# Cross-attention and feed-forward layer in fp32: mask and row maximum of the scores in one VectorE operation per head, with an additive mask tile

## The chip, the cores and the metric

The kernel runs on one core of one Trainium2 chip. The time is the device time of one execution in microseconds (us). The kernel before has 1134.42 us as the median of three runs (1134.33 to 1135.5 us).

## The reference, cut to what matters

```python
# x: (2, 2048, 512), ctx: (2, 128, 512), mask: (2, 1, 2048, 128) int32; 16 heads of 32
def layer(x, ctx, mask):
    q, k, v = heads(layernorm(x), Wq, bq), heads(ctx, Wk, bk), heads(ctx, Wv, bv)
    scores = einsum('bhqd,bhkd->bhqk', q, k) / sqrt(32)
    scores = where(mask == 0, -1e9, scores)
    weights = softmax(scores, axis=-1)
    x = x + einsum('bhqk,bhkd->bhqd', weights, v) @ Wo.T + bo
    h = relu(layernorm(x) @ W1 + b1)          # 512 -> 2048
    return x + h @ W2 + b2                    # 2048 -> 512
```

The mask is one row of 128 keys for each token, the same for all 16 heads. The change touches only the step from `scores` to the softmax: masking, the row maximum, and the sign in which the masked scores are stored.

## The kernel before, in words

The 4096 tokens are worked in eight blocks of 512 (`NB`), each of four tiles of 128 tokens, the two batches in turn. The kernel has two stages. The attention stage goes over all blocks and writes the sum `x2` to DRAM; the feed-forward stage then goes over them again. Products are done as three fp32r matmuls of split operands (`three`, L450: low by high, high by low, high by high, lines L452, L453, L454), 128x512 each.

**Units.** An attention block has 16 units (`UNITS`), unit u being head group c = u // 4 (four heads) and token tile t = u % 4. Every engine has its own program, in order, with a step for each unit, and semaphores between them:

- PE (L551): `scores(u)` into one of two PSUM banks (`S_BANK`, L480), which may be written again once unit u-2 has given it free (`masked`); `turn(u-3)` (L489), four transposes of the probabilities; then the steps of other products that a table written out by hand (`STEPS`, L64) puts in this slot: "q" and "q0" (query projection), "x" (transposes of the normalised input), "o" (output projection); and `p_v` (L498) in slots 3, 7, 11 and 15.
- VectorE (L849): `copy_predicated` of the scores from PSUM into `sc` where the mask is set (L860; `sc` was filled with -1e9 before), in slots 0 to 3 bn_stats of the next input, `invert(u-1)` (L843, reciprocal of the row sums, which waits for ScalarE's exponentials of unit u-1), then `tensor_reduce` of the maximum, negated (L867), then `late(u-1)` (L825: the low halves of what ScalarE took out of PSUM, and sums), and in slots 6 to 9 `normalise` (L757).
- ScalarE (L707): `pT_out(u-3)`, then `exps(u)` (L678), four activations of 128x128 with the bias `neg_max` and a row sum as accumulator output, then the high halves `x_hi`, `q_hi`, `oT_out`.
- GpSimd (L999): `scale(u-1)` (L947, the probabilities by the inverse row sums), `fill(t)` (L944: the 128x512 memset of `sc[:, t]`, in slots 13, 14, 15 of a block and 0 of the next), `rstds` in slot 5, `add_bias` in slots 1, 4, 7, 8.
- SyncE (L368) issues the transfers, the mask of the next block (256 KB) at the start of a block, after the previous block's last `masked`.

`copy_predicated` works as follows:

```python
dve.copy_predicated(sc[:, t], mask_sb[:, blk.b, t, :].unsqueeze(1).to_broadcast([P, 4, KEYS]),
                    S_BANK[u % 2][:, :].rearrange("p (h k) -> p h k", k=KEYS)).then_inc(masked, 1)
```

**The start.** SyncE issues x, the context, `wk`, `wq`, the mask, `wv` and so on in this order (L345 to L352). GpSimd sets `minus_half`, `eps`, `ident` and `kbd_hi`, fills the four tiles of `sc` (L976), makes the inverse standard deviations (`rstds(1)`, L978), sets `kbd_lo` to zero (L979), then waits for `wq` and splits its last two quarters (L993 to L995, semaphore `wq_split`), and then makes `kbd_hi` of head group 1 (L997). PE does 52 transposes of `ident` as a warm-up (L529), four "x" jobs, `k_product(0)` and `(1)`, then waits for `wq_ready` and for `wq_split` (L544, L545), and does the first "q0" job (L547) and `k_product(2)`; the first unit of block 0 follows. ScalarE copies `kbd_hi` of group 0 only after `kbd_lo` is zero (`made`, L700). VectorE normalises four tiles of x (L806), takes the low halves, splits two quarters of `wq` (L811) and makes the low half of the keys, `kbd_low(0)` (L796, L815).

**The end of the stage.** PE begins with `up(0, 0)` and `up(0, 1)` of the feed-forward once `masked` has reached UNITS * NB - 1 and UNITS * NB (L631, L635).

Of the kernel before, what the change touches and what calls it, by code (L numbers as in the profile page):

```python
# [33 lines left out]
ALU = mybir.AluOpType  # L34
ACT = mybir.ActivationFunctionType
AX = mybir.AxisListType

P = 128
# [3 lines left out]
KEYS = 128  # L42
# [4 lines left out]
TILES = BLOCK // P  # L47
NB = B * S // BLOCK
# [9 lines left out]
MASKED = -1000000000.0  # L58
# [99 lines left out]
def wait(eng, sem, value):  # L158

    if not isinstance(value, int) or value > 0:  # L160
        eng.wait_ge(sem, value)


def build(nc, x, ctxT, mask, wqT, bq, wkT, bk, wvT, bv, woT, bo, w1, b1, w2, b2, x2_dram, out):
    ctx = ExitStack()
    with ctx:
# [57 lines left out]
        pT = sb("pT", [P, 2, 4, BLOCK])  # L224
        mask_sb = sb("mask_sb", [P, 2, TILES, KEYS], I32)
        end_a = top[0]
# [21 lines left out]
        def sem(name):  # L248
            return ctx.enter_context(nc.semaphore(name))
# [30 lines left out]
        masked = sem("masked")  # L280
# [12 lines left out]
        passed = sem("passed")  # L293

# [3 lines left out]
        filled = sem("filled")  # L298
# [44 lines left out]
        def _(sp):  # L343
# [24 lines left out]
            def attention(blk):  # L368
# [12 lines left out]
                if not blk.last:  # L381

                    wait(sp, masked, blk.at(UNITS))
                    sp.dma_start(mask_sb[:, 1 - b], mask_v[1 - b, blk.i + b]).then_inc(in_mask[1 - b], 16)
# [64 lines left out]
        def _(pe):  # L449
# [30 lines left out]
            def scores(blk, u):  # L480
                c, t = divmod(u, TILES)
                wait(pe, masked, blk.at(UNITS, u - 1))
                if t == 0:
                    pe.wait_ge(job_out, blk.q_ready(c))
                tok = slice(t * P, (t + 1) * P)
                three(S_BANK[u % 2][:, :], qT_hi[:, c % 2, tok], qT_lo[:, c % 2, tok],
                      kbd_hi[:, blk.batch, c, :], kbd_lo[:, blk.batch, c, :], True, True).then_inc(scored, 1)
# [143 lines left out]
            pe.wait_ge(masked, UNITS * NB - 1)  # L631
# [3 lines left out]
            pe.wait_ge(masked, UNITS * NB)  # L635
# [15 lines left out]
        def _(act):  # L651
# [26 lines left out]
            def exps(blk, u):  # L678
                t = u % TILES
                act.wait_ge(maxed, blk.at(UNITS, u + 1))  # L680
                wait(act, turned, blk.at(UNITS, u - 3))
                for j in range(4):
                    last = act.activation(pr[:, t, j, :], sc[:, t, j, :], ACT.Exp, bias=neg_max[:, t, j:j + 1],  # L683
                                          accum_out=row_sum[:, t, j:j + 1])
                last.then_inc(exped, 1)
# [60 lines left out]
        def _(dve):  # L746
# [102 lines left out]
            def attention(blk):  # L849
                for u in range(UNITS):  # L850
# [3 lines left out]
                    if c == 0:  # L854
                        dve.wait_ge(filled, blk.at(TILES, t + 1))
                    if u == 0:
                        dve.wait_ge(in_mask[blk.b], blk.i * 16 + 16)
                    dve.sem_inc(passed, 1)

                    dve.copy_predicated(sc[:, t], mask_sb[:, blk.b, t, :].unsqueeze(1).to_broadcast([P, 4, KEYS]),  # L860
                                        S_BANK[u % 2][:, :].rearrange("p (h k) -> p h k", k=KEYS)).then_inc(masked, 1)
# [4 lines left out]
                    dve.wait_ge(masked, blk.at(UNITS, u + 1))  # L866
                    dve.tensor_reduce(neg_max[:, t, :], sc[:, t], AX.X, ALU.max, negate=True).then_inc(maxed, 1)  # L867
# [58 lines left out]
        def _(pool):  # L926
# [17 lines left out]
            def fill(t):  # L944
                pool.memset(sc[:, t], MASKED).then_inc(filled, 1)  # L945

# [29 lines left out]
            for t in range(TILES):  # L976
                fill(t)
            rstds(1)  # L978
            pool.memset(kbd_lo[:].bitcast(F32), 0.0).then_inc(made, 1)  # L979
# [19 lines left out]
            def attention(blk):  # L999
                for u in range(UNITS):  # L1000
# [18 lines left out]
                    if u > UNITS - TILES and not blk.last:  # L1019
                        fill(u - 1 - (UNITS - TILES))  # L1020
                    if u == 0 and not blk.first:
                        fill(TILES - 1)
# [64 lines left out]
```

## Time and profile before

| | |
|---|---|
| runs | 1134.33, 1134.42, 1135.5 us; median 1134.42 us |
| profiled execution | span 1131.3 us from its first to its last instruction, 3.1 us under the median; no time of its own was listed |
| PE | busy 1113.0 us (98%) |
| VectorE (DVE) | busy 567.2 us (50%) |
| ScalarE (ACT) | busy 430.9 us (38%) |
| GpSimd (POOL) | busy 343.1 us (30%) |
| attention stage | from about 23.6 us (first scores) to about 405 us, 48 us a block |

The profile is one execution with every instruction's start and duration. Instructions of an engine are pipelined: a row's duration runs until its result is written, and the next instruction of the engine can start before that. So what an instruction costs its engine is read from start to start. PE is matrix multiplication, PEld its weight load; an idle time before an instruction is shown in square brackets with what ended it.

### The profile page before, as it was taken

The numbers are of one execution on the slowest core, as the hardware profiler recorded it, in microseconds if no ns is written. First come the engines' busy times: TensorE is split into PE (matmuls) and PEld (weight loads), VectorE is DVE, ScalarE is ACT, GpSimd is POOL, SyncE is SP. The second block draws the span as 40 slices with busy tenths as digits, with TensorE's granted clock in tenths as the row PEclk, the third lists the DMA queues.
The fourth block names the chain that finished last, engine by engine and source line by source line (L and its number), as shares of the span: only waits on it lengthen the run. The fifth ranks groups of instructions, "written<-read, shape, count | busy, mean of one in ns | idle before, by whom it ended". The sixth has DMA issues, their size and how long they took to land.

```text
span 1131.3 us, 16504 instructions
## 1 busy us (share of the span) xinstructions
PE 1113.0 (98%) x5348; PEld 891.2 (79%) x5348; DVE 567.2 (50%) x1048; ACT 430.9 (38%) x1415; POOL 343.1 (30%) x354
## 2 busy tenths in 40 slices
PE   8999999999999999999999999999999999999998
PEld 7667777777777778888888888888888888888887
DVE  6988888787887843343234224224224224224222
ACT  3798888788788841111111111111111111111110
POOL 5665545455464679912002002002002001000100
PEclk9999999999999999999999999999999999999999
DMA  9012121221214235211002003003003003001000
GB/s 325 12 37 75 55 96 53 90 74 47 84 48 140 94 98 182 75 49 63 1 19 93 0 0 111 0 0 111 0 0 111 0 0 111 0 0 62 14 1 37
DMA packets 46184, 67.00 MB, mean 59 GB/s; under 512 B 4272, under 2 KB 17072, under 8 KB 46128
## 3 DMA queue, kind: packets, MB, share of 16 engines
q1 hardware_dynamic: 45696, 66.34, 17.5%
q8 instruction: 23, 0.38, 0.1%
q14 instruction: 33, 0.27, 0.1%
q10 hardware_dynamic: 432, 0.01, 0.0%
HBM read 49.56 MB, written 16.78 MB: 59 GB/s over the span
## 4 chain that ended last, share of the span: by engine, by line
PE 78%; issue 7%; POOL 6%; DVE 5%; ACT 3%; DMA 0%; POOLq 0%; DVEq 0%; ACTq 0%
PE bank L452 24%; PE bank L454 24%; PE bank L453 24%; POOL pr L951 4%; ACT pr L683 2%; PE bank L495 2%; PE bank L467 2%; PE bank L508 1%; POOL res L942 1%; DVE neg_max L867 1%; DVE sc L860 1%; DVE xn L759 1%; POOL sc L945 0%; DVE stats L749 0%; ACT pT L675 0%
## 5 line engine op out<-in xcount | busy, mean ns | idle before, releaser
L733 ACT ACTIVATE h_raw<-bank,b_col 128x512 f32<-128x512 f32 x128 | 88.3, 691 | 592.7 <-PE bank L454 592.7
L886 DVE CAST h_hi<-h_raw 128x512 fp32r<-128x512 f32 x128 | 63.8, 499 | 456.3 <-ACT h_raw L733 456.3
L683 ACT ACTIVATE pr<-sc,neg_max 128x128 f32<-128x128 f32 x512 | 200.7, 399 | 49.9 <-DVE neg_max L867 49.9
L452 PE MATMUL bank<-w_chunk,h_lo 128*128 128x512 f32 x512 | 200.5, 392 | 0.0
L454 PE MATMUL bank<-w_chunk,h_hi 128*128 128x512 f32 x512 | 199.4, 389 | 0.0
L452 PE MATMUL bank<-xT_hi,w_chunk 128*128 128x512 f32 x512 | 199.4, 389 | 0.0
L454 PE MATMUL bank<-xT_hi,w_chunk 128*128 128x512 f32 x512 | 199.2, 389 | 0.0
L453 PE MATMUL bank<-w_chunk,h_hi 128*128 128x512 f32 x512 | 199.2, 389 | 0.0
L453 PE MATMUL bank<-xT_lo,w_chunk 128*128 128x512 f32 x512 | 199.2, 389 | 0.0
L951 POOL TENSOR_TENSOR pr<-pr,row_inv 128x512 f32<-128x512 f32 x128 | 133.4, 1042 | 174.6 <-DVE row_inv L847 174.3
L942 POOL TENSOR_TENSOR res<-res,b_row 128x512 f32<-128x512 f32 x32 | 45.5, 1453 | 403.8 <-DMA res<-x_between 403.7
L860 DVE COPY_PREDICATED sc<-mask_sb,bank 128x512 f32<-128x512 int32 x128 | 95.5, 746 | 46.6 <-PE bank L454 40.4
L454 PEld LDWEIGHTS bank<-w_chunk,h_hi 128*128 128x128 f32 x512 | 96.1, 188 | 20.1
L454 PEld LDWEIGHTS bank<-xT_hi,w_chunk 128*128 128x128 f32 x512 | 96.1, 188 | 19.9
L452 PEld LDWEIGHTS bank<-xT_hi,w_chunk 128*128 128x128 f32 x512 | 96.1, 188 | 19.9
L453 PEld LDWEIGHTS bank<-xT_lo,w_chunk 128*128 128x128 f32 x512 | 96.1, 188 | 19.9
L453 PEld LDWEIGHTS bank<-w_chunk,h_hi 128*128 128x128 f32 x512 | 96.2, 188 | 19.6
L452 PEld LDWEIGHTS bank<-w_chunk,h_lo 128*128 128x128 f32 x512 | 96.1, 188 | 19.5
L890 DVE TENSOR_TENSOR h_lo<-h_raw,h_hi 128x512 fp32r<-128x512 f32 x128 | 101.2, 790 | 3.4
L683 ACT ACTIVATION_READ_ACCUMULATOR pr<-sc,neg_max 128x1 f32 x512 | 100.4, 196 | 0.0
L867 DVE TENSOR_REDUCE neg_max<-sc 128x4 f32<-128x512 f32 x128 | 85.1, 665 | 0.0
L675 ACT ACTIVATE pT<-bank 128x512 f32<-128x512 f32 x128 | 75.6, 592 | 10.5 <-PE bank L495 10.5
(70 smaller groups left out, 1490.4 us busy)
## 6 DMA issues: line engine op xcount, KB each, us to landing
xn<-in_x SPq DMA_DIRECT2D x32, 256.0 KB, 2.8
res<-in_x SPq DMA_DIRECT2D x32, 256.0 KB, 3.1
x_between<-res SPq DMA_DIRECT2D x32, 256.0 KB, 2.0
xn<-x_between SPq DMA_DIRECT2D x32, 256.0 KB, 2.7
w_stage<-in_w SPq DMA_DIRECT2D x32, 256.0 KB, 3.0
res<-x_between SPq DMA_DIRECT2D x32, 256.0 KB, 3.6
out<-res SPq DMA_DIRECT2D x32, 256.0 KB, 2.1
mask_sb<-in_mask SPq DMA_DIRECT2D x8, 256.0 KB, 3.2
```

The costliest lines, as they stand in the source:

```text
L452: pe.matmul(out_ap, a_lo, b_hi, start=start, stop=False)
L453: pe.matmul(out_ap, a_hi, b_lo, start=False, stop=False)
L454: return pe.matmul(out_ap, a_hi, b_hi, start=False, stop=stop)
L675: act.activation(pT[:, c % 2, :, t * P:(t + 1) * P], T_BANK[u % 2][:, :].rearrange("p (h j) -> p h j", j=P), ACT.Copy).then_inc(pT_ready, 1)
L683: last = act.activation(pr[:, t, j, :], sc[:, t, j, :], ACT.Exp, bias=neg_max[:, t, j:j + 1], accum_out=row_sum[:, t, j:j + 1])
L733: act.activation(h_raw[:, m % 2, :], UP_BANK[m % 2][:, :], ACT.Relu, bias=b1_col[:, m:m + 1]).then_inc(relued, 1)
L860: dve.copy_predicated(sc[:, t], mask_sb[:, blk.b, t, :].unsqueeze(1).to_broadcast([P, 4, KEYS]), S_BANK[u % 2][:, :].rearrange("p (h k) -> ...
L867: dve.tensor_reduce(neg_max[:, t, :], sc[:, t], AX.X, ALU.max, negate=True).then_inc(maxed, 1)
L886: dve.tensor_copy(h_hi[:, m % 2, :], h_raw[:, m % 2, :]).then_inc(hi_done, 1)
L890: dve.tensor_tensor(h_lo[:, m % 2, :], h_raw[:, m % 2, :], h_hi[:, m % 2, :].bitcast(F32), ALU.subtract).then_inc(h_ready, 1)
L942: pool.tensor_tensor(res[:, t, :], res[:, t, :], row[:], ALU.add).then_inc(biased, 1)
L951: pool.tensor_tensor(pr[:, t], pr[:, t], row_inv[:, t, :].unsqueeze(2).to_broadcast([P, 4, KEYS]), ALU.mult).then_inc(scaled, 1)
```

## The change

The mask is turned once per block into a tile of numbers to add, 0 where the mask is set and -3.0e38 where it is not, and it is written over the integers (`mask_bias` at the place of `mask_sb`). GpSimd does this (`make_bias`): for the first block between `rstds(1)` and the memset of `kbd_lo`, for the others in slot 15 of the block before, behind `scale(14)`. VectorE does four `tensor_tensor_reduce` in each unit, one per head, in place of the predicated copy and the reduction. Each adds the mask tile to the scores in PSUM, multiplies by -1, writes the result to `sc` and the minimum to `neg_max`. `exps` gets scale -1. The fills of `sc` and the semaphores `masked` and `filled` go; who waited for `masked` (PE's `scores` and first `up`, SyncE's mask transfer) waits for `maxed`. `invert(u-1)` comes behind the four new operations of unit u.

```diff
-MASKED = -1000000000.0
+MASKED = -3.0e38
...
+        mask_at = top[0]
         mask_sb = sb("mask_sb", [P, 2, TILES, KEYS], I32)
+        mask_bias = sb("mask_bias", [P, 2, TILES, KEYS], at=mask_at)
...
-                    wait(sp, masked, blk.at(UNITS))
+                    wait(sp, maxed, blk.at(UNITS))
...
-                wait(pe, masked, blk.at(UNITS, u - 1))
+                wait(pe, maxed, blk.at(UNITS, u - 1))
...
                     last = act.activation(pr[:, t, j, :], sc[:, t, j, :], ACT.Exp, bias=neg_max[:, t, j:j + 1],
-                                          accum_out=row_sum[:, t, j:j + 1])
+                                          scale=-1.0, accum_out=row_sum[:, t, j:j + 1])
...
                     wait(dve, exped, blk.at(UNITS, u - 3))
-                    if c == 0:
-                        dve.wait_ge(filled, blk.at(TILES, t + 1))
                     if u == 0:
-                        dve.wait_ge(in_mask[blk.b], blk.i * 16 + 16)
+                        dve.wait_ge(bias_made, blk.at(1, 1))
                     dve.sem_inc(passed, 1)
-
-                    dve.copy_predicated(sc[:, t], mask_sb[:, blk.b, t, :].unsqueeze(1).to_broadcast([P, 4, KEYS]),
-                                        S_BANK[u % 2][:, :].rearrange("p (h k) -> p h k", k=KEYS)).then_inc(masked, 1)
+                    for j in range(4):
+
+                        last = dve.tensor_tensor_reduce(
+                            sc[:, t, j, :], S_BANK[u % 2][:, j * KEYS:(j + 1) * KEYS], mask_bias[:, blk.b, t, :],
+                            -1.0, 3.4e38, ALU.add, ALU.min, neg_max[:, t, j:j + 1])
+                    last.then_inc(maxed, 1)
                     if u in STATS_SLOTS:
                         count(STATS_SLOTS[u], blk.at(16, 32))
                     if not (blk.first and u == 0):
                         invert(*blk.unit(u - 1))
-                    dve.wait_ge(masked, blk.at(UNITS, u + 1))
-                    dve.tensor_reduce(neg_max[:, t, :], sc[:, t], AX.X, ALU.max, negate=True).then_inc(maxed, 1)
...
-            def fill(t):
-                pool.memset(sc[:, t], MASKED).then_inc(filled, 1)
+            def make_bias(blk):
+
+                pool.wait_ge(in_mask[blk.b], blk.i * 16 + 16)
+                pool.sem_inc(seen, 1)
+                pool.tensor_scalar(mask_bias[:, blk.b], mask_sb[:, blk.b], 0.0, MASKED, ALU.is_equal,
+                                   ALU.mult).then_inc(bias_made, 1)
...
-            for t in range(TILES):
-                fill(t)
             rstds(1)
+            make_bias(blocks_first[0])
             pool.memset(kbd_lo[:].bitcast(F32), 0.0).then_inc(made, 1)
...
-                    if u > UNITS - TILES and not blk.last:
-                        fill(u - 1 - (UNITS - TILES))
-                    if u == 0 and not blk.first:
-                        fill(TILES - 1)
+                    if u == UNITS - 1 and not blk.last:
+                        make_bias(Block(blk.i + blk.b, 1 - blk.b))
```

## Rows read from the trace of the kernel before

**Rows 1.** Part 1 of the page: engine, busy us (share), instructions.
```profile
PE 1113.0 (98%) x5348; PEld 891.2 (79%) x5348; DVE 567.2 (50%) x1048; ACT 430.9 (38%) x1415; POOL 343.1 (30%) x354
```
**Rows 2.** Busy us by engine of a steady stretch: PE, PEld, DVE, ACT, POOL, clock, DMA.
```profile
270.00:330.00 60.00, 59.24 (x322) 44.64 (x321) 49.33 (x98) 51.78 (x203) 32.58 (x35) 1.00 0.17 58
```
**Rows 3.** Waits, 150 to 390 us: who for whom, us in total, times, longest.
```profile
PE bank L467 <- DVE qT_lo L770: 3.0, 4, 0.8
...
PEld bank L452 <- DVE sc L860: 1.7, 2, 0.8
```
**Rows 4.** Timeline of POOL at the start: start us, us, what, idle before.
```profile
8.70 3.51 POOL L979 MEMSET kbd_lo<- 128x4096 f32 x1
13.46 0.87 POOL L929 TENSOR_SCALAR wq_hi<-wq_raw 128x512 fp32r<-128x512 f32 x1 [1.25 <-DMA wq_raw<-in_wqT]
...
16.37 1.27 POOL L931 TENSOR_TENSOR wq_lo<-wq_raw,wq_hi 128x512 fp32r<-128x512 f32 x1
```
**Rows 5.** The issue of the first mask's transfer (L350), and its landing.
```profile
L350 SPq DMA_DIRECT2D mask_sb<-in_mask x1: 561/561/561, 4.2 to 4.2; - x1
...
DMA to landing us min/median/max: 10.1/10.1/10.1
```
**Rows 6.** Timeline of DVE at the start.
```profile
8.87 4.99 DVE L759 TENSOR_SCALAR xn<-xn,mean_var,rstd 128x512 f32<-128x512 f32 x4 [1.52 <-POOL rstd L938]
...
18.71 1.75 DVE L803 TENSOR_TENSOR kbd_lo<-k_raw,kbd_hi 32x256 fp32r<-32x256 f32 x4
```
**Rows 7.** Timeline of PE at the start.
```profile
12.55 1.56 PE L467 MATMUL bank<-ident,xn 128*128 128x128 f32 x12 [2.13 <-DVE xn L759]
...
15.12 3.62 PE L535 MATMUL bank<-ctx_raw,wk_raw 128*128 128x256 f32 x16
18.84 0.50 PE L452 MATMUL bank<-xT_hi,wq_lo 128*128 128x512 f32 x1
```
**Rows 8.** Busy us of PE in two stretches of the warm-up (first pair of numbers).
```profile
1.60:4.00 2.40, 2.40 (x12) 2.40 (x12) 0.51 (x1) 1.28 (x1) 2.40 (x1) 1.00 0.81 241
...
8.00:10.50 2.50, 2.42 (x23) 2.18 (x20) 1.63 (x1) 0.00 (x0) 2.50 (x2) 1.00 1.05 397
```
**Rows 9.** Group by line of DVE, 150 to 390 us: busy us, mean ns | idle before.
```profile
L860 DVE COPY_PREDICATED sc<-mask_sb,bank 128x512 f32<-128x512 int32 x80 | 59.7, 746 | 36.1 <-PE bank L454 31.4 <-issue 2.4 <-ACT pr L683 2.4
```
**Rows 10.** Timeline of DVE in block 0: a 256-wide operation and its successor.
```profile
30.32 0.44 DVE L793 TENSOR_SCALAR k_raw<-bank,bk_col 128x256 f32<-128x256 f32 x1
30.69 0.73 DVE L860 COPY_PREDICATED sc<-mask_sb,bank 128x512 f32<-128x512 int32 x1
```
**Rows 11.** Groups by line of ACT, 150 to 390 us: an accumulator output.
```profile
L683 ACT ACTIVATE pr<-sc,neg_max 128x128 f32<-128x128 f32 x319 | 125.1, 399 | 27.5 <-DVE neg_max L867 27.5
L683 ACT ACTIVATION_READ_ACCUMULATOR pr<-sc,neg_max 128x1 f32 x319 | 62.6, 196 | 0.0
```
**Rows 12.** Timeline of one block's slots 10 and 11 (DVE and the waiting PE).
```profile
244.32 0.74 DVE L860 COPY_PREDICATED sc<-mask_sb,bank 128x512 f32<-128x512 int32 x1
245.08 0.18 DVE L847 RECIPROCAL row_inv<-row_sum 128x4 f32<-128x4 f32 x1
245.18 0.65 DVE L867 TENSOR_REDUCE neg_max<-sc 128x4 f32<-128x512 f32 x1
...
245.75 0.74 DVE L770 SCALAR_TENSOR_TENSOR qT_lo<-bank,bq_col,qT_hi 128x512 fp32r<-128x512 f32 x1
...
246.62 0.65 PE L467 MATMUL bank<-ident,xn 128*128 128x128 f32 x4 [0.76 <-DVE qT_lo L770]
```
**Rows 13.** Timeline over a block's end: slot 15 to slot 3 of the next.
```profile
310.10 0.17 DVE L847 RECIPROCAL row_inv<-row_sum 128x4 f32<-128x4 f32 x1
...
311.80 0.75 DVE L860 COPY_PREDICATED sc<-mask_sb,bank 128x512 f32<-128x512 int32 x1 [0.27 <-PE bank L454]
...
315.82 1.04 POOL L951 TENSOR_TENSOR pr<-pr,row_inv 128x512 f32<-128x512 f32 x1 [1.04 <-DVE row_inv L847]
...
318.29 0.60 PE L495 MATMUL bank<-ident,pr 128*128 128x128 f32 x4
```

More of the change, by code:

```diff
@@ L279, in build @@
         wq_ready = sem("wq_ready")
-        masked = sem("masked")
         maxed = sem("maxed")
@@ L293, in build @@
         passed = sem("passed")
+        seen = sem("seen")
         zeroed = sem("zeroed")
@@ L297, in build @@
         kbd_hi_done = sem("kbd_hi_done")
-        filled = sem("filled")
+        bias_made = sem("bias_made")
         scaled = sem("scaled")
@@ L630, in _ @@
             turn(*end.unit(-3))
-            pe.wait_ge(masked, UNITS * NB - 1)
+            pe.wait_ge(maxed, UNITS * NB - 1)
             pe.wait_ge(job_out, end.prev().job("x", TILES - 1) + 1)
@@ L634, in _ @@
             turn(*end.unit(-2))
-            pe.wait_ge(masked, UNITS * NB)
+            pe.wait_ge(maxed, UNITS * NB)
             up(0, 1)
```

## The prediction, made before the result was known

> **What bounds the kernel now.** I read the page first: PE is busy for 98% of the span and DVE for 50% [rows 1]. That is a mean over two stages. In a steady stretch of attention PE is still busy 59.24 us of 60, DVE 49.33 and ACT 51.78 [rows 2]. So even where the changed instructions run, PE sets the pace, and DVE has 10.7 us of 60 to spare, 8.5 us of a block of 48. The waits show the same from the other side. DVE's longest wait is for PE's scores, 31.4 us over five blocks [rows 9]; the largest wait of PE for another engine is four times 0.8 us, 3.0 in all, behind DVE's `qT_lo` [rows 3]. One such gap of 0.76 us stands in each steady block. That is the prize of a faster DVE: at most about 0.75 us a block, 5.3 us over the seven blocks behind the first. The feed-forward stage holds none of the changed instructions. The start does: until the first "q0" job at 18.84 us [rows 7] PE waits for others, and there GpSimd's order is changed. I read the start last and most closely.
>
> **The new operation.** No row shows a `tensor_tensor_reduce`. What it replaces costs DVE, from start to start, 0.64 us for the copy and 0.57 for the reduction (245.18 to 245.75 [rows 12]; the copy is read as its duration of 0.746 [rows 9] less the overlap of about 0.1 that its neighbours show), 1.21 a unit; the reciprocal between them takes 0.10 before and after. The nearest row to a 128-wide read of PSUM is the 256-wide one at 30.32, whose successor starts 0.37 later [rows 10]; the 4-wide reciprocal takes 0.10 [rows 12]. Halfway lies 0.24 us. ACT's operation with an accumulator output is two instructions, the second 196 ns long [rows 11], of which the engine pays about 0.09 from start to start. If DVE's is like it, a head costs 0.24 + 0.09 = 0.33, a unit 1.3 us. Lower end: no second instruction, 4 x 0.23 = 0.9. Upper end: nothing overlaps, 4 x (0.34 + 0.18) = 2.1, by the 0.44 of the 256-wide row less 0.10 and the reciprocal's full 0.18. I take 1.3, as the overlap is seen at every DVE instruction. So the fused form saves DVE nothing: 16 units x 0.09 = 1.4 us more in a block, against 8.5 idle.
>
> The Trainium skill (VectorE: DVE Perf Modes, "Two Vector instructions with no wait between them") says that an operation which writes out its accumulator is two instructions, the operation and a read of the accumulator. By that the lower end of 0.9 falls away; without it that end stays.
>
> **The start: GpSimd's order.** Removed are four fills (1.8 us, by the 3.51 of a memset eight times as long [rows 4]), which GpSimd did while it would have waited for the statistics: nothing gained. Added is `make_bias`, which waits for the first mask. It is issued at 4.2 us and lands 10.1 us later, at 14.3 [rows 5]. Behind that wait stand, on GpSimd, the memset of `kbd_lo`, which began at 8.70 and takes 3.5, and the two splits of `wq`, from 13.46 to 17.64 [rows 4]. New: mask 14.3, `make_bias` about 0.7 (the integer compare has no row; between an eighth of the memset, 0.44, and the two-input operation's 1.27, nearest to the 0.87 of a tensor_scalar of this shape, which ran beside DVE [rows 4]), 15.0; memset to 18.5; splits 4.2 to 22.7. PE's q0 waits for the splits, so it starts at about 22.7 or later, where it was at 18.84 [rows 7]: +3.8 us.
>
> It becomes more, since the two engines stop each other on SBUF. The first of the four `normalise` at 8.87 should take 0.5 as the rest do; the four took 4.99, as the first ended only after the memset [rows 4, 6]. DVE's split of `wq` (two 512-wide operations of about 0.6, as in [rows 12]) and `kbd_low(0)` (four of 0.42 [rows 6]), both with two SBUF inputs, now meet GpSimd's memset and splits. Each that gets in between two GpSimd operations delays them by about its own 0.4; I count four, with one of them beside time that is lost anyway, 1.5 us, with none as the lower end and six as the upper. Term: 3.8 + 1.5 = **+5.3 us** (3.8 to 6.2). What gets earlier by the moved memset (the normalised tiles, by about 3 us) gains nothing, because q0 waits for the splits. Nothing later takes the delay back, as all of block 0 follows from q0.
>
> **PE's rate after the longer gap.** PE would end the two `k_product` at about 16.4 and then be idle until about 24. The warm-up shows both rates: 12 transposes in 2.40 us at first, 23 in 2.42 later [rows 8]; the second is the full one, 2.4 GHz by the two levels, though the granted clock column says 1.00 for both. The slow rate lasted 5.8 us behind an idle PE and cost 2.9. A gap of 2.13 us kept the full rate (12 transposes in 1.56 [rows 7]). A gap of 7.6 is nearer to the idle start than to 2.13, so I take **+2.0** of the 0 to 2.9.
>
> The Trainium skill (TensorE: Matmul & The Clock Gate, "Part 1: The HAM clock gate (the "warmup" mystery)") says that an idle PE falls back to 1.2 GHz and has to be busy again for a while before it gets 2.4. That speaks for a price here.
>
> **Steady blocks.** `make_bias` stands behind `scale(14)` in slot 15. The reciprocal of unit 14 now follows the new operations, at 310.7 rather than 310.10; `scale(14)` (0.23 behind it and 1.04 long, as `scale(0)` is) ends at 312.0, `make_bias` at 312.7, so unit 0 starts on DVE 0.9 us later than 311.80 [rows 13]. Behind it in order: four new operations to 314.0, bn_stats 0.6 (as every 512-wide operation of [rows 12]), the reciprocal of unit 15, `oT_low` 0.6, unit 1 from 315.4 with its bn_stats to 317.3; only then the reciprocal of unit 0, which was done in time to start `scale(0)` at 315.82. Now 317.5 to 318.6, and PE's `turn(0)` was at 318.29 [rows 13]: PE stands 0.3 us. By unit 4 DVE has caught up. In slots 8 to 11 the maximum comes about as late as before, while the reciprocal comes 0.6 later and GpSimd's operations with it, which lets `normalise` in between them; I get `qT_lo` 0.2 us earlier and the gap of 0.76 [rows 12] shorter by that. The banks of the scores are given free 0.6 us later; PE has waited for one only twice in five blocks, 1.7 us in all [rows 3], so I take nothing for it, and half a microsecond a block as its end. The fills that go ran beside DVE's reads of PSUM: nothing, and what covered them is GpSimd's idle time. Seven blocks x (0.3 - 0.2) = **+0.7** (-5.3 with the whole gap closed; up to +14 if the unit costs 1.54, as below). In block 0 DVE also makes keys and values, and the way from the maximum to `turn` has less slack; the later reciprocals cost something there and the earlier maxima of slots 0 to 3 give some back. I take **+0.3** (-1 to +1.5, one to three times the 0.6 by which the reciprocal moves).
>
> Sum: 5.3 + 2.0 + 0.7 + 0.3 = 8.3 us. The profiled execution spans 1131.3 us, 3.1 under the median of the runs; nothing outside its span changes, so it becomes 1139.6 and the runs 1134.4 + 8.3 = **1142.7 us**, 0.7% slower.
>
> **Rivals.**
> - *DVE pays the pair in full* (0.20). If DVE's second instruction costs what ACT's pair does (125.1 + 62.6 us for 319 with overlap: 0.385 a pair from start to start), a unit is 1.54 us, 5.3 us more load in a block, 44.8 of 48; the stalls at slots 3 and 11 grow to some 2 us a block: 1134.4 + 7.6 + 14 = 1156. With 2.1 a unit DVE would need over 50 of 48 us, and 30 us and more come on top, 1170. For it: eight instructions in place of two. Against: every DVE neighbour overlaps.
> - *A cheap operation ends on the other side* (0.09). Below 1.0 us a unit, the maximum and `qT_lo` come 0.6 and more earlier, the 0.76 gap closes in seven blocks (-5.3), block 0 gives 1; with a start of +3.8 and no price for the rate: 1131.9. It decides only if the unit is under 1.0 us and PE keeps its rate.
> - *PE keeps its rate and the SBUF meetings cost nothing* (0.15): 1134.4 + 3.8 + 1.0 = 1139.2.
> - *It does not do what it says*: fused in the program, but with the accumulator read DVE runs as long as before. That is in my forecast. That the start hides its delay, so that nothing is measured (0.06): for this the mask would have to land by 11 us, and with 10.1 us on the queue it does not.
>
> **How the numbers follow.** The forecast has 0.50. What a measurement of this kernel can tell from no change is 0.2%, 2.3 us. Faster holds the cheap operation and little else, 0.09; same takes the hidden start and the edge of the cheap case, 0.10; slower the rest, 0.81. The range leaves out 1131.9 below and the dearest case above: 1135 to 1159.
>
> **What would show it.** Right: in the changed profile the memset of `kbd_lo` starts at about 15, the first q0 matmul at about 24, with starts 0.43 us apart at first; DVE has eight instructions a unit at 0.33 a pair; unit 0 waits for `mask_bias` each block; the feed-forward has the same length. Wrong: q0 before 22 us (the mask landed early), or DVE busy over 45 us in 48, which makes the pair's price the main term, or a steady block shorter than 47.5 us.

## The result, and the profile after

The changed kernel takes 1139.05 us (median of 5 runs, 1137.57 to 1139.5) against 1134.42 (median of 5 runs, 1134.33 to 1135.5): ratio 1.0036, 95% interval 1.0023 to 1.0048. It is slower, as forecast, by 4.6 us where 8.3 were forecast; the time lies inside the range of 1135 to 1159. The profiled execution spans 1135.3 us, 4.0 more than before.

I cut both traces at the same events: the first q0 matmul, the first matmul of each block's `scores(0)`, and the first `up`. Times are us.

| | before | after | difference | forecast |
|---|---|---|---|---|
| q0 begins | 18.84 | 24.14 | +5.30 | +5.3 |
| q0 to first scores | 4.73 | 6.03 | +1.30 | +2.0 |
| block 0 | 46.07 | 43.46 | -2.61 | +0.3 |
| blocks 1 to 6 | 288.84 | 289.85 | +1.01 | } +0.7 |
| block 7, to the first `up` | 43.63 | 42.71 | -0.92 | } |
| from there to the end | 729.17 | 729.13 | -0.04 | 0 |
| span | 1131.3 | 1135.3 | +4.0 | +8.3 |

Each column is one execution, and the start is not the same in every execution. In the kernel before as profiled PE does the transposes of x at the full rate; in the version that changes only the place of `make_bias` (the first experiment below) they begin 0.6 us later and stand at half rate behind 3.31 us without work (the first number behind the five engines is the granted clock, 0.52), and q0 begins at 20.27:

```profile
13.14:16.50 3.36, 3.36 (x16) 3.25 (x17) 2.99 (x5) 1.77 (x3) 2.60 (x3) 0.52 1.08 370
```

In the kernel before with only its order changed, whose median is 1134.41, part of the same work is slow too and q0 begins at 20.34. The profiled span before also lies 3.1 us under the median time, where every other profiled execution spans 1.8 to 2.3 us less than its own time. So +5.30 belongs to this pair; against an execution like those two it would be 3.8. The execution after lies 1.5 us under its median, and with the same start two of the experiments took 6.88 and 7.18 us from q0 to the scores and not 6.03. Differences of the medians are the safer ones.

Block 4 opens the second pass of the program's loop and is 49.2 us long before and 49.3 after, where the other steady blocks have 47.9 and 48.1; the cause of that was not looked for.

Part 1 of the page after [rows 1]:

```profile
PE 1114.9 (98%) x5348; PEld 890.7 (78%) x5348; DVE 515.8 (45%) x1816; ACT 429.5 (38%) x1415; POOL 345.7 (30%) x330
```

DVE is busy for 51.4 us less (567.2 before), although it now issues eight instructions where it had two. The groups by line over the whole span, after: count, busy us, mean ns, then the idle time before them:

```profile
L861 DVE CUSTOM_DVE_ANT_0 sc<-bank,mask_bias 128x128 f32<-128x128 f32 x512 | 118.5, 286 | 102.5 <-PE bank L456 78.5 <-POOL mask_bias L949 16.9 <-issue 4.6
...
L861 DVE DVE_READ_ACCUMULATOR2_ANT neg_max<- 128x1 f32 x512 | 42.4, 83 | 0.2
...
L949 POOL TENSOR_SCALAR mask_bias<-mask_sb 128x512 f32<-128x512 int32 x8 | 15.5, 1940 | 5.6 <-DMA mask_sb<-in_mask 5.5
```

Two things stand out. A head is two instructions, 286 and 83 ns, and `make_bias` takes 1.94 us, not the 0.7 of the forecast. What a head costs is not the sum of its durations; the timeline of DVE after, in the same slots as [rows 12], shows it:

```profile
393.39 0.29 DVE L861 CUSTOM_DVE_ANT_0 sc<-bank,mask_bias 128x128 f32<-128x128 f32 x1 [0.53 <-PE bank L456]
393.61 0.08 DVE L861 DVE_READ_ACCUMULATOR2_ANT neg_max<- 128x1 f32 x1
393.61 0.28 DVE L861 CUSTOM_DVE_ANT_0 sc<-bank,mask_bias 128x128 f32<-128x128 f32 x1
...
394.24 0.08 DVE L861 DVE_READ_ACCUMULATOR2_ANT neg_max<- 128x1 f32 x1
394.24 0.17 DVE L849 RECIPROCAL row_inv<-row_sum 128x4 f32<-128x4 f32 x1
394.33 0.72 DVE L772 SCALAR_TENSOR_TENSOR qT_lo<-bank,bq_col,qT_hi 128x512 fp32r<-128x512 f32 x1
```

Head follows head by 0.21 us. The read of the accumulator starts in the same hundredth as the next operation and pushes nothing back. From the first operation to the reciprocal it is 393.39 to 394.24, 0.85 us a unit (4 x 0.21 = 0.84) where copy and reduction cost 1.21. That is under the 0.9 that the prediction had as the lower end.

The start, POOL after [rows 4]; the columns are start and duration in us, in brackets the idle time and what ended it:

```profile
14.40 1.94 POOL L949 TENSOR_SCALAR mask_bias<-mask_sb 128x512 f32<-128x512 int32 x1 [5.52 <-DMA mask_sb<-in_mask]
16.29 3.51 POOL L983 MEMSET kbd_lo<- 128x4096 f32 x1
19.89 0.62 POOL L930 TENSOR_SCALAR wq_hi<-wq_raw 128x512 fp32r<-128x512 f32 x1
...
22.74 1.31 POOL L932 TENSOR_TENSOR wq_lo<-wq_raw,wq_hi 128x512 fp32r<-128x512 f32 x1
```

The memset waits for the mask and its conversion, the splits for the memset, and PE for the splits. PE after, at the same place [rows 7], and the same two stretches as windows (PE's busy time first, the granted clock behind the five engines):

```profile
24.14 0.76 PE L454 MATMUL bank<-xT_hi,wq_lo 128*128 128x512 f32 x1 [8.33 <-issue]
24.71 0.63 PE L455 MATMUL bank<-xT_lo,wq_hi 128*128 128x512 f32 x1
...
26.84 0.46 PE L454 MATMUL bank<-xT_hi,wq_lo 128*128 128x512 f32 x1
27.14 0.39 PE L455 MATMUL bank<-xT_lo,wq_hi 128*128 128x512 f32 x1
```
```profile
24.10:26.80 2.70, 2.66 (x6) 2.15 (x7) 0.71 (x2) 0.00 (x0) 1.54 (x4) 0.50 1.06 381
26.80:28.30 1.50, 1.50 (x8) 1.20 (x7) 0.00 (x0) 0.00 (x0) 0.06 (x1) 0.95 0.19 56
```

Behind 8.33 us without work PE gets a clock of 0.50, the 1.2 GHz level: six matmuls stand 0.43 us apart, the next ones 0.23. That costs six times 0.2, and it is the 1.3 of the table.

Block 0 is where the forecast missed. Its window before (the first row) and after:

```profile
23.57:69.64 46.07, 43.07 (x213) 29.68 (x212) 40.66 (x83) 34.67 (x139) 27.87 (x34) 1.00 0.16 51
```
```profile
30.17:73.63 43.46, 42.56 (x214) 29.64 (x213) 34.48 (x179) 35.23 (x141) 27.33 (x32) 1.00 0.09 26
```

DVE (the third pair) fell from 40.66 to 34.48 us, and PE's idle time from 3.0 to 0.9 us. In this block DVE had 5.4 us to spare, less than in a steady one, so that PE waited for it: by the waits, 1.5 for `xT_lo`, 0.6 for `qT_lo`, 0.6 for `v_sb`. After, 0.9 for `xT_lo` is left.

In the steady blocks one wait replaced another. Waits of PE for other engines after, 150 to 390 us [rows 3]: who for whom, us, times, longest:

```profile
PE bank L497 <- POOL pr L956: 3.1, 8, 0.8
PE bank L454 <- DVE neg_max L861: 0.2, 1, 0.2
```

The 0.76 us behind `qT_lo` is gone in every block. A wait for POOL's `scale` has come, at the start of each block. The timeline of such a start, after [rows 13]:

```profile
315.66 1.04 POOL L956 TENSOR_TENSOR pr<-pr,row_inv 128x512 f32<-128x512 f32 x1 [2.16 <-DVE row_inv L849]
...
316.67 1.94 POOL L949 TENSOR_SCALAR mask_bias<-mask_sb 128x512 f32<-128x512 int32 x1
...
318.90 0.29 DVE L861 CUSTOM_DVE_ANT_0 sc<-bank,mask_bias 128x128 f32<-128x128 f32 x1 [2.62 <-POOL mask_bias L949]
...
322.98 1.04 POOL L956 TENSOR_TENSOR pr<-pr,row_inv 128x512 f32<-128x512 f32 x1 [1.34 <-DVE row_inv L849]
...
324.07 0.66 PE L497 MATMUL bank<-ident,pr 128*128 128x128 f32 x4 [0.33 <-POOL pr L956]
```

Read it downwards: `scale(14)`, behind it `make_bias`, DVE idle for 2.62 us until that ends, and five microseconds later PE standing for the scaled weights. The second is the one that the prediction wrote down, `turn(0)` behind `scale(0)`. The two pauses so named are about 0.19 and 0.33 to 0.42 us a block (0.8 and 0.3 to 0.4 in blocks 1 and 4; blocks 6 and 7 have only the second).

### The profile page after: what moved, and what is told of

Same layout as the page of the kernel before. It is cut to its first block, busy times and chain, and to the rows that moved or that the text cites. A ratio compares the mean times of both kernels' runs of the same rounds, so it can differ in the third digit from the quotient of the medians.

```text
span 1135.3 us, 17244 instructions
## 1 busy us (share of the span) xinstructions
PE 1114.9 (98%) x5348; PEld 890.7 (78%) x5348; DVE 515.8 (45%) x1816; ACT 429.5 (38%) x1415; POOL 345.7 (30%) x330
## 4 chain that ended last, share of the span: by engine, by line
PE 78%; issue 10%; POOL 10%; DVE 1%; POOLq 0%; ACT 0%; DVEq 0%
PE bank L454 24%; PE bank L456 24%; PE bank L455 24%; POOL pr L956 6%; PE bank L469 2%; PE bank L497 2%; POOL res L943 2%; POOL mask_bias L949 1%; PE bank L510 1%; PE bank L532 1%; PE bank L523 1%; DVE sc L861 1%; PE bank L537 0%; POOL rstd L939 0%; DVE stats L751 0%
## 5 line engine op out<-in xcount | busy, mean ns | idle before, releaser
L887 DVE CAST h_hi<-h_raw 128x512 fp32r<-128x512 f32 x128 | 66.1, 516 | 454.6 <-ACT h_raw L735 454.6
L861 DVE CUSTOM_DVE_ANT_0 sc<-bank,mask_bias 128x128 f32<-128x128 f32 x512 | 118.5, 286 | 102.5 <-PE bank L456 78.5
L497 PEld LDWEIGHTS bank<-ident,pr 128*128 128x128 f32 x512 | 62.4, 140 | 27.0 <-POOL pr L956 12.1
```

Of the source, the lines that this page charges most:

```text
L497: last = pe.transpose(T_BANK[u % 2][:, j * P:(j + 1) * P], pr[:, t, j, :], ident[:, :])
L861: last = dve.tensor_tensor_reduce(sc[:, t, j, :], S_BANK[u % 2][:, j * KEYS:(j + 1) * KEYS], mask_bias[:, blk.b, t, :], -1.0, 3.4e38, ALU. ...
L887: dve.tensor_copy(h_hi[:, m % 2, :], h_raw[:, m % 2, :]).then_inc(hi_done, 1)
```

## The experiments

**The start: GpSimd's order.** First with the first `make_bias` behind the splits of `wq`, all else as changed.

```diff
             rstds(1)
-            make_bias(blocks_first[0])
             pool.memset(kbd_lo[:].bitcast(F32), 0.0).then_inc(made, 1)
...
+            make_bias(blocks_first[0])
             pool.wait_ge(wq_split, KC)
             kbd_high(1)
```


> The changed kernel with one move: the first make_bias stands on GpSimd behind the splits of wq, so kbd_lo is zeroed at once. Theory A (the late start is the order on GpSimd): first scores of block 0 back from 30.17 to about 23.6 us, the PE keeps its full rate, time 1139.05 - 6.6 = 1132.5 us, 1.9 us under the kernel before. Rival (the late start comes from the longer program or the loading of the new VectorE operation): first scores stay near 30 us and the time near 1139.

Measured: 1132.81 us, ratio 0.9983 (0.9974 to 0.9992), 6.2 us less than the changed kernel. PE has no gap in front of q0 (20.27) and runs at full rate from the first matmul: scores at 25.01, 5.2 us earlier. That is not the 23.6 that was expected; the 1.4 us between are the later and half-rate transposes of x shown above. Block 0 (43.47) and blocks 1 to 6 (290.06) stay as changed. So the place of this one instruction costs more than the whole loss; the rest of the change gains a little.

Then the wait alone, in the kernel before:

```diff
             rstds(1)
+            pool.wait_ge(in_mask[0], 16)
             pool.memset(kbd_lo[:].bitcast(F32), 0.0).then_inc(made, 1)
```


> The kernel before with nothing but a wait for the first mask on GpSimd ahead of the memset of kbd_lo. Theory A: memset from 14.3 us rather than 8.7, splits of wq end at about 22, first q0 matmul at about 22 rather than 18.84, PE idle for 6 us and at half rate behind it (+1.3), time 1134.4 + 3.4 + 1.3 = 1139. Rival (only the 1.94 us of make_bias itself and the new operation cost the start): +0 to +1 us.

Measured: 1138.57 us, ratio 1.0032 (1.002 to 1.0044). POOL and PE of this run:

```profile
14.40 3.51 POOL L980 MEMSET kbd_lo<- 128x4096 f32 x1 [5.07 <-DMA mask_sb<-in_mask]
```
```profile
22.18 0.77 PE L452 MATMUL bank<-xT_hi,wq_lo 128*128 128x512 f32 x1 [5.94 <-issue]
```

With no new operation at all, a wait for the mask in front of the memset costs 4.1 us. Against the profile before, q0 is 3.3 later, and behind the gap of 5.94 us PE's rate is down for eleven matmuls, so q0 to scores takes 6.95 us, 2.2 more. Together that is 5.5 us; the scores begin at 29.13, and 4.1 is what is left against the 25.0 to 25.1 of the two other executions named above. The number of slow matmuls is not fixed, nor does it follow the length of the gap: six behind the changed kernel's 8.33 us, eleven behind these 5.94.

The rate by itself: 70 transposes of the identity, into a bank that is rewritten, fill the gap of the changed kernel.

```diff
+            pe.wait_ge(job_out, TILES)
+            for _ in range(70):
+                pe.transpose(JOB_BANK[2][:, 0:P], ident[:, :], ident[:, :])
             pe.wait_ge(wq_ready, KC // 2)
             pe.wait_ge(wq_split, KC)
-            pe.wait_ge(job_out, TILES)
```


> The changed kernel with 70 more transposes of ident by PE between k_product(1) and q0, in the gap from 15.9 to 24 us. Theory A (the slow first six matmuls of q0 come from PE's idle gap): q0's matmuls 0.23 us apart from the first, first scores at 28.9 rather than 30.2, time 1137.8. Rival (they are slow for another cause, such as SBUF traffic or a clock schedule of its own): starts 0.43 us apart for six matmuls again, 1139.05.

Measured: 1136.62 us, ratio 1.0018 (1.0009 to 1.0027). q0 starts as late as in the changed kernel, but its matmuls are 0.23 us apart:

```profile
15.77 7.80 PE L548 MATMUL bank<-ident 128*128 128x128 f32 x70
24.20 0.47 PE L454 MATMUL bank<-xT_hi,wq_lo 128*128 128x512 f32 x1 [0.62 <-issue]
24.50 0.39 PE L455 MATMUL bank<-xT_lo,wq_hi 128*128 128x512 f32 x1
```

Scores start at 28.91 instead of 30.17, 1.3 us; the medians differ by 2.4. The rate is a term of its own, between these two values; the profiled execution of the changed kernel, with its six slow matmuls, is the shortest of five.

**Block 0: the order or the price?** The change also moves the reciprocal behind the maximum. In the kernel before, that alone:

```diff
+                    dve.wait_ge(masked, blk.at(UNITS, u + 1))
+                    dve.tensor_reduce(neg_max[:, t, :], sc[:, t], AX.X, ALU.max, negate=True).then_inc(maxed, 1)
                     if not (blk.first and u == 0):
                         invert(*blk.unit(u - 1))
-                    dve.wait_ge(masked, blk.at(UNITS, u + 1))
-                    dve.tensor_reduce(neg_max[:, t, :], sc[:, t], AX.X, ALU.max, negate=True).then_inc(maxed, 1)
```


> The kernel before with its two operations, but the reduction ahead of the reciprocal, as in the changed one. Theory B (block 0 became 2.6 us shorter because the maximum no longer stands behind the wait for ScalarE's exponentials): block 0 about 2 us shorter, the gaps behind qT_lo smaller, time about 1132. Rival (the gain is the cheaper operation, 0.84 us a unit in place of 1.21): block 0 within 0.7 us of 46.07, time within 1 us of 1134.4.

Measured: 1134.41 us, ratio 0.9997 (0.9988 to 1.0006). Block 0 takes 45.90 us and waits for `xT_lo` 1.4 as before. The order alone gives 0.2, so the expectation that it makes block 0's gain falls. That is at the old price of the pair; the order comes back below.

**The steady blocks: where `make_bias` stands, and on which engine.** To the first edit above is added:

```diff
-                    if u == UNITS - 1 and not blk.last:
+                    if u == 12 and not blk.last:
                         make_bias(Block(blk.i + blk.b, 1 - blk.b))
```


> The kernel with make_bias behind the splits, and in steady blocks make_bias moved from slot 15 to slot 12, where GpSimd has idle time. Theory C (the two new gaps of PE behind GpSimd's scale at the start of each block, 0.19 + 0.37 us and more in blocks 1 and 4, come from unit 0's wait for make_bias, 1.94 us long): both gaps go, blocks 1 to 6 shorter by 0.6 us each and block 0 by 0.8, time 1132.8 - 4 = 1129 us. Rival (they come from the reciprocal's place behind the four fused operations): gaps stay, 1132.8.

Measured: 1126.34 us, ratio 0.9926 (0.9913 to 0.994), faster than the kernel before. Blocks 1 to 6 take 284.77 us, 5.3 less than with slot 15; a typical one is 47.07 long (before 47.86, after 48.08). PE has no pause over 150 ns in them, but for block 4, at the loop's second pass. Expected were 1129 us, 0.6 less in a block; it is 1.0, and block 0 did not get the 0.8 shorter that was expected (43.39). The 1.0 is the two pauses and nothing else, since a pause costs more than its bracket. The lines of the second one, after and in this run:

```profile
275.44 0.40 PE L456 MATMUL bank<-kbd_hi,qT_hi 128*128 128x512 f32 x1
276.20 0.66 PE L497 MATMUL bank<-ident,pr 128*128 128x128 f32 x4 [0.37 <-POOL pr L956]
```
```profile
265.96 0.39 PE L456 MATMUL bank<-kbd_hi,qT_hi 128*128 128x512 f32 x1
266.19 0.60 PE L497 MATMUL bank<-ident,pr 128*128 128x128 f32 x4
```

The bracket counts from the end of the row in front, 0.4 us long, and without a pause the next one starts 0.23 behind its start. From start to start it is 0.76 against 0.23, and the first two transposes stand 0.06 further apart: 0.59 us for a bracket of 0.37. The first pause costs 0.40 for 0.19. In the same way the gap of 0.76 behind `qT_lo` was worth 0.80. So a steady block went from 47.87 to 48.06 by -0.80 and +0.99.

```diff
+            def make_bias(blk):
+                dve.wait_ge(in_mask[blk.b], blk.i * 16 + 16)
+                dve.sem_inc(seen, 1)
+                dve.tensor_scalar(mask_bias[:, blk.b], mask_sb[:, blk.b], 0.0, MASKED, ALU.is_equal,
+                                  ALU.mult).then_inc(bias_made, 1)
+            make_bias(blocks_first[0])
...
+                    if u == 13 and not blk.last:
+                        make_bias(Block(blk.i + blk.b, 1 - blk.b))
```

This is `make_bias` on DVE, with both calls on GpSimd taken out:

> The mask tile made by VectorE instead of GpSimd: before the first unit, and in slot 13 of each block, where VectorE then idles for 4.7 us. Theory C: as with slot 12 on GpSimd, 1129 us; VectorE takes 0.3 to 0.6 us for it in place of GpSimd's 1.94. At the start it costs VectorE that time between qT_lo and the first unit, where it idles 1.3 us: nothing. Rival (slot 13 delays late work that PE waits for): no better than 1132.8.

Measured: 1125.24 us, ratio 0.9914 (0.99 to 0.9927); blocks 1 to 6 284.30. The group by line and a steady window of this run [rows 2]:

```profile
L855 DVE TENSOR_SCALAR mask_bias<-mask_sb 128x512 f32<-128x512 int32 x8 | 3.4, 426 | 0.2
```
```profile
270.00:330.00 60.00, 59.98 (x327) 45.33 (x325) 41.96 (x221) 50.59 (x196) 31.45 (x30) 1.00 0.20 62
```

The same operation on the same tiles is 0.43 us on DVE and 1.94 on GpSimd. PE is busy for 59.98 us of 60: outside block 4 the steady blocks have nothing left to give to a faster helper. It is 1.1 us faster than slot 12 on GpSimd, but the intervals of the two ratios overlap.

Is it the compare? The same values for masks of 0 and 1, by other arithmetic, all else as changed:

```diff
-                pool.tensor_scalar(mask_bias[:, blk.b], mask_sb[:, blk.b], 0.0, MASKED, ALU.is_equal,
+                pool.tensor_scalar(mask_bias[:, blk.b], mask_sb[:, blk.b], 1.0, -MASKED, ALU.subtract,
                                    ALU.mult).then_inc(bias_made, 1)
```


> The changed kernel with the mask tile computed as (mask - 1) * 3e38, which holds for the mask's values 0 and 1, in place of the compare. Theory E (the compare makes GpSimd's operation 1.94 us long, other tensor_scalar of this shape take 0.62 to 0.87): it takes about 0.8, the start is 1.1 us earlier and the gaps at the block starts shrink, time 1139.05 - 1.1 - 3 = 1135. Rival (the integer input does): 1.94 us again and 1139.05.

Measured: 1139.09 us, ratio 1.0038 (1.0024 to 1.0052).

```profile
L949 POOL TENSOR_SCALAR mask_bias<-mask_sb 128x512 f32<-128x512 int32 x8 | 15.5, 1932 | 6.1 <-DMA mask_sb<-in_mask 5.5
```

1932 ns against 1940: the arithmetic is not it. What differs from the 0.62 us `tensor_scalar` at L930 is the int32 input and the plain float32 output; that it is the input was argued, and not isolated.

**The price of a unit.** Each head twice, the extra result going to tiles that are written over or not read, on the version with slot 12:

```diff
                     for j in range(4):
+                        dve.tensor_tensor_reduce(
+                            pr[:, t, j, :], S_BANK[u % 2][:, j * KEYS:(j + 1) * KEYS],
+                            mask_bias[:, blk.b, t, :], -1.0, 3.4e38, ALU.add, ALU.min, extra_max[:, t, j:j + 1])
                         last = dve.tensor_tensor_reduce(
```


> The slot-12 kernel with every fused operation done twice, the extra one into tiles that are overwritten later, so that a unit costs VectorE 1.68 us instead of 0.84. It shows what the prediction's dearer operation (1.3 to 1.54 us a unit) would have cost. Theory D (PE's pace holds while VectorE has room, its load goes from about 33 to 46.5 us of a 48 us block): the gaps behind qT_lo return and grow, +1 to +3 us a block, time 1137 to 1153. Rival (PE's order hides it all): 1129. Rival (VectorE becomes the bound): over +4 us a block, above 1161.

Measured: 1160.42 us, ratio 1.0223 (1.0207 to 1.0238), 34 us more than with slot 12 alone: block 0 +7.4, blocks 1 to 6 +21.7, block 7 +4.6. A unit is 1.69 us. The time lies above the 1137 to 1153 expected, and just under the 1161 of the rival in which DVE becomes the bound; a steady block is 50.4. PE's waits for other engines, 150 to 390 us:

```profile
PE bank L471 <- DVE qT_lo L774: 7.3, 5, 1.5
PE bank L499 <- POOL pr L960: 2.6, 8, 0.8
PE bank L456 <- DVE neg_max L865: 2.6, 4, 1.6
```

The rival in which the pair costs 1.54 a unit had its mechanism right: a dearer unit brings the gap behind `qT_lo` back, 1.5 us in every block. It needed a price that the chip does not charge here.

Next, the forecast's own price. In the changed kernel the extra operation for heads 0 and 2 alone makes a unit 1.26 us:

```diff
                     for j in range(4):
+                        if j % 2 == 0:
+                            dve.tensor_tensor_reduce(
+                                pr[:, t, j, :], S_BANK[u % 2][:, j * KEYS:(j + 1) * KEYS],
+                                mask_bias[:, blk.b, t, :], -1.0, 3.4e38, ALU.add, ALU.min, extra_max[:, t, j:j + 1])
```


> The changed kernel with two of its four fused operations done twice (the extra ones into tiles that are overwritten later), so that a unit costs VectorE 1.26 us, about the 1.3 that the prediction took, in place of 0.84. Theory F (the prediction's sum failed by the price of the operation, and holds at that price): 1142.7 us, block 0 near 46 us, steady blocks near 48.3. Rival (its working of the blocks was wrong too): block 0 or the steady blocks off by over 1 us each, time above 1147 or below 1141.

Measured: 1153.99 us, ratio 1.0162 (1.0145 to 1.0178), far above the 1142.7 of the forecast. Block 0 takes 46.47, which is the forecast's 46.07 + 0.3 within 0.1. The steady blocks take 49.6 us where 48.0 were forecast. So the expected rival holds, in which the working of the blocks was wrong too. PE's waits show a second pause behind `scale` at each block start:

```profile
PE bank L498 <- POOL pr L960: 8.1, 10, 0.8
PE bank L470 <- DVE qT_lo L773: 2.2, 5, 0.5
PE bank L455 <- DVE neg_max L865: 1.2, 1, 1.2
```

With the same unit, but `make_bias` behind the splits at the start and in slot 12, by the diffs shown above:

```diff
-                    if u == UNITS - 1 and not blk.last:
+                    if u == 12 and not blk.last:
                         make_bias(Block(blk.i + blk.b, 1 - blk.b))
```

> The slot-12 kernel with two of its four fused operations done twice, a unit of 1.26 us, but no wait for the mask tile at the block start. It splits the 10 us by which the kernel with 1.26 us and make_bias in slot 15 lay above the prediction's sum. Theory J (GpSimd's 1.94 us of make_bias at the block start makes the two gaps of 0.8 us, the dearer operation only the qT_lo gap of 0.4 to 0.5): steady blocks 47.6 us rather than 49.6, block 0 still about 46.4, time 1126.3 + 3 + 7 x 0.5 = 1133. Rival (the dearer operation makes them by itself, through the late reciprocals): steady blocks above 49 and the time above 1142.

Measured: 1135.15 us, ratio 1.0007 (0.9997 to 1.0016): 18.8 us back. Between the two profiles it is 20, 7 of it at the start and 13 in the blocks 1 to 7. The 1133 expected is missed by 2: block 4 is 50.86 long. A steady block is 47.55, block 0 again 46.47, and in this window the pauses behind `scale` are left in block 4 only:

```profile
PE bank L470 <- DVE qT_lo L773: 2.2, 5, 0.5
PE bank L498 <- POOL pr L960: 1.7, 2, 0.8
PE bank L455 <- DVE neg_max L865: 0.9, 1, 0.9
```

So `make_bias` at the block's start costs 2.0 us a block with a unit of 1.26 and 1.0 with 0.84. The two prices do not add. My reading, which no run isolates: what DVE loses while it waits for the mask it has to make up, and a cheap unit lets it.

Last, the order again, in the version with `make_bias` on DVE:

```diff
                     dve.sem_inc(passed, 1)
+                    if not (blk.first and u == 0):
+                        invert(*blk.unit(u - 1))
                     for j in range(4):
...
-                    if not (blk.first and u == 0):
-                        invert(*blk.unit(u - 1))
```


> The kernel with the mask tile made on VectorE, with the reciprocal of unit u-1 ahead of the fused operations of unit u. Theory H (the order matters little while VectorE has room; GpSimd gets the reciprocals 0.84 us earlier, the maxima come later behind ScalarE's exponentials): within 2 us of 1125.24. Rival (the maximum behind the wait for the exponentials makes ScalarE idle between units, and PE waits behind it): steady blocks back to 47.9 us and the time to 1132 or more.

Measured: 1131.29 us, ratio 0.9964 (0.995 to 0.9978), 6.1 us more than with the maximum first; block 0 is 45.59 (+2.1), blocks 1 to 6 +2.4, block 7 +1.1. Neither expectation held whole: it is not within 2 us, and a typical steady block stays at 47.1 where the rival had 47.9; of the +2.4, 1.3 are in block 1 and 0.7 in block 4. After the fourth experiment the price alone seemed to make the gain. It does not: the order gave nothing at 1.21 us a unit and gives 6 at 0.84. By the waits of block 0, `xT_lo` is again waited for 1.6 us, `qT_lo` and `v_sb` 0.4 each. The reciprocal waits for ACT's exponentials, and ahead of the maximum it makes the maximum wait too. Its group in block 0 of this run (24.79 to 70.38 us):

```profile
L849 DVE RECIPROCAL row_inv<-row_sum 128x4 f32<-128x4 f32 x14 | 2.5, 178 | 7.6 <-ACT pr L685 7.4
```

With the maximum first DVE waits for ACT there for 0.2 us in block 0, and in the kernel before, whose dearer unit leaves less time to wait, for 1.9. That fits the order paying only at the cheap price. What is shown is that the gain needs both; that the path runs through this wait is an inference from these rows.

**The best version.** `make_bias` on DVE, and a longer warm-up of PE:

```diff
-WARM_UP = 52
+WARM_UP = 80
```

> The kernel with the mask tile made on VectorE, with 80 instead of 52 transposes ahead of the first real work of PE, which fill its idle stretch from 9.9 to 13 us. Theory I (that idle stretch puts PE back to its slow rate in part of the executions, so that first scores come at 24.6 to 25.1 instead of 23.6): first scores at 23.6, 1 us less, 1124.2 us. Rival (the late start has another cause, or the extra transposes delay the first job): 1125.24 or more.

Measured: 1124.23 us (1124.16 to 1124.57), ratio 0.9904 (0.9887 to 0.9921). It beats both kernels, the one before by 10.2 us. Against 52 transposes it is 1.0 us, but the intervals of the two ratios overlap (0.99 to 0.9927 there), so that gain is not clear of noise. In the two profiles 0.6 is at the start: the transposes of x stand 0.11 us apart and not 0.21, and q0 is at 19.23 instead of 19.82; scores begin at 24.00, not the 23.6 expected. The blocks 1 to 6 differ by 0.5, nearly all of it in block 4, for which I have no cause.

## Why the prediction was right in sign and wrong in size

**The start, +5.3: the way was right, the size in part luck.** Between the two profiles q0 moved by 5.30, along the way that was written down: mask 14.3 (14.40), memset, splits, q0. Against another execution of a start like the one before, with q0 at 20.3, it would be 3.8. One piece was off inside it. `make_bias` took 1.94, not 0.7, which adds 1.2; the meetings on SBUF cost less than the 1.5 set for them. From the start of the memset at 16.29 to 24.14 it is 7.85 us, against 3.5 + 4.2 = 7.7 without a further meeting. The sum comes out by the two errors together.

**PE's rate, +2.0: right in kind.** Six matmuls at half rate cost 1.3 here, and eleven cost 2.2 in the kernel before with the wait; two other executions of the changed start had eleven and twelve, 2.2 and 2.5. The Trainium skill (TensorE: Matmul & The Clock Gate, "Part 1: The HAM clock gate (the "warmup" mystery)") says that PE falls back to 1.2 GHz when idle; the granted clock of 0.50 agrees.

**The step that failed: the price of the new operation,** 0.33 a head and 1.3 a unit, with 0.9 as its lower end. It is 0.21 and 0.84. I gave the read of the accumulator 0.09, by ACT's pair; DVE's read costs nothing from start to start. And I put the main operation at 0.24, between a 256-wide and a 4-wide row, and it is 0.21 with the read. From this comes block 0: at 1.26 us a unit it measured 46.47, as forecast, and at 0.84 43.46; the new order has its share, as without it block 0 is 45.59 at 0.84. That is -2.6 instead of +0.3, 2.9 of the 4.3 us between the sum and the profiled difference of 4.0. The cheap operation was a rival with 0.09, and its prize (the gap behind `qT_lo` closed, block 0 shorter) came. It did not turn the sign: up to the first scores 6.6 us were lost in the profile and not its 3.8, as PE's rate fell too, and the pauses at the block starts took back what the gap gave.

The rival "PE keeps its rate and the SBUF meetings cost nothing" has the number, 1139.2 for 1139.05. That is luck: the meetings did cost next to nothing, but PE's rate fell (a granted clock of 0.50), `make_bias` took 1.94 us, and block 0 and the closed gap, for which it has no more than the forecast, gave the difference back.

The Trainium skill (VectorE: DVE Perf Modes, "Two Vector instructions with no wait between them") says that an operation with an accumulator output is two instructions, and that an instruction is held until the earlier ones have finished when its operands start in another group of 32 partitions than those before it; here all start at partition 0. The trace agrees with both: two instructions a head, and a successor 0.21 us after the start of one that lasts 0.29. I used the first half and let it take away the lower end; the second half is what spoke for a cheap pair. The Trainium skill (VectorE: DVE Perf Modes, "The TRN2 errata — SBUF-src ops pay a fixed extra latency per instruction") gives 120 cycles and one per element, at 0.96 GHz, for a Vector operation that reads PSUM, and advises tiles of 512 or more. From that page an estimate is 0.26 us a head and 1.03 a unit. Measured from start to start, the four small ones cost 0.84, less than the estimate and less than the 1.21 of the two wide ones that they replace; here the measurement decides.

**The second error: `make_bias`, 0.7 for 1.94,** with 1.27 as the upper end. The row taken as nearest was a float32 `tensor_scalar`. It hardly shows in the result, as the cheap unit offsets it: the blocks 1 to 7 come to +0.1 (1.01 - 0.92) against +0.7. At the forecast's own unit price `make_bias` in slot 15 costs 13 us over the blocks 1 to 7 (300.07 + 45.09 against 288.99 + 43.08 with slot 12), and the time is 1154, not 1142.7. How much of the 13 is its length and how much its place stays open, as no run has one of 0.7 us in slot 15. So the small miss in the total hides two larger ones of opposite sign, this one and the unit's price.

**The steady blocks:** the mechanism was there, PE's `turn` waiting at the block's start for 0.2 and 0.4 us by the brackets and 1.0 from start to start (0.3 was forecast), and the 0.76 closed fully where 0.2 was forecast.

## What to carry to other kernels

Price an operation by the distance from its start to the next one's start, and where no row shows it, give the range an end at which the second instruction is free. A wait on an in-order queue costs what stands behind it: moving one `make_bias` behind two splits, and the others off the block's start, turned a change that loses 4.6 us into one that gains 8. When DVE gets cheaper, look for the gain in the block where DVE had least to spare, here block 0, and put the result that other engines wait for ahead of any instruction that itself waits; at the old price this paid nothing, at the new one 6 us. And read a pause from start to start as well: its bracket gave 0.37 us of 0.59.

## What was not expected of the hardware

- A 128-wide `tensor_tensor_reduce` from PSUM and SBUF lasts 286 ns, its accumulator read 83 ns, and pair follows pair by 0.21 us (512 pairs).
- A `tensor_scalar` of 128x512 from int32 to float32 takes 1.94 us on GpSimd with a compare and 1.93 with a subtraction, and 0.43 on DVE.
- After a gap in PE's work, the slow stretch differed in length: six matmuls after 8.33 us, eleven after 5.94 us and, in the run without the compare, after 8.38 us (6.88 us from q0 to scores), and twelve after 8.12 us in the changed kernel with a unit of 1.26.
